# Row fetches by byte offset in a graph network kernel: two pieces per row, and a second step of each eighth batch fetched by SyncE and ScalarE

## The diff under test

The list holds byte offsets (row number times row bytes, computed once on VectorE), one list per table; the tables are viewed as flat bytes, so the register is the offset itself. Each row moves as two pieces with a gap of eight floats between them in the buffer. In stage D the last two steps of the second batch of an octet are fetched, 256 rows per octet: SyncE takes 160 (before 128), ScalarE 96, twelve per slot, issued between its turn of the rows and its turn of the sums. Stage B keeps its 128 rows and their slots.

```diff
-ROWS_D = (19, 19) + (18,) * 5 + (0,)
+ROWS_D = (23,) * 6 + (22, 0)
+ROWS_D_ACT = (12,) * 8
+KV_BYTES, H_BYTES = 8 * HID, 4 * HID
+GAP = 8
...
-        direct_kv, direct_kv_in = cB.take(2 * HID), sem("direct_kv_in")
+        direct_kv, direct_kv_in = cB.take(2, HID + GAP), sem("direct_kv_in")
...
-        direct_h, direct_h_in = cD.take(HID), sem("direct_h_in")
+        direct_h = cD.take(2, 2, HF + GAP)
+        direct_h_in = sem("direct_h_in")
...
+        def row_offsets(eng, tab, o, p0, n, row_bytes):
+
+            if not n:
+                return []
+            return nc.values_load_multi_w_load_instructions(
+                tab[bass.ds(o, 1), p0:p0 + n], engines=[eng], min_val=0, max_val=(N - 1) * row_bytes,
+                skip_runtime_bounds_check_because="edges name nodes")[1]
+
+        def fetch_kv(eng, offsets, p0, done):
+
+            rows_u8 = kv_tab.bitcast(U8).rearrange("n f -> (n f)")
+            for p, offset in enumerate(offsets, p0):
+                eng.dma_start(direct_kv[p:p + 1, :, 0:HID].bitcast(U8),
+                              rows_u8[bass.ds(offset, KV_BYTES)].rearrange("(o t f) -> o t f", o=1, t=2)).then_inc(done, 16)
+
+        def fetch_h(eng, offsets, q0, done):
+
+            rows_u8 = h2_tab.bitcast(U8).rearrange("n f -> (n f)")
+            for q, offset in enumerate(offsets, q0):
+                eng.dma_start(direct_h[q % P:q % P + 1, q // P, :, 0:HF].bitcast(U8),
+                              rows_u8[bass.ds(offset, H_BYTES)].rearrange("(o t f) -> o t f", o=1, t=2)).then_inc(done, 16)
...
-            def fetch(to, tab, numbers, p0, done):
-
-                for p, number in enumerate(numbers, p0):
-                    sp.dma_start(to[p:p + 1, :], tab[bass.ds(number, 1), :]).then_inc(done, 16)
...
-                fetch(direct_h, h2_tab, numbers, sum(ROWS_D[0:r]), direct_h_in)
+                fetch_h(sp, offsets, q0, direct_h_in)
                 if r == 7:
-                    sp.wait_ge(direct_h_in, o * 16 * P + 16 * P)
+                    sp.wait_ge(direct_h_in, o * (32 * P) + 32 * P)
...
-                for b in range(B if first or r != 1 else B - 1):
+                for b in range(B if first or r != 1 else B - 2):
                     gather(rows[k][:, b, :], h2_tab, idx[k][:, b:b + 1], rows_in[k])
...
(ScalarE, slot of stage D)
+                q0 = sum(ROWS_D) + sum(ROWS_D_ACT[0:r])
+                offsets = row_offsets(mybir.EngineType.Activation, direct_h_tab, o, q0, ROWS_D_ACT[r], H_BYTES) if filling else []
...
                     keep1_features(n + 1, 1 - k)
+                if r == 0 and not first and filling:
+                    act.wait_ge(direct_set, (OCTETS + o) * 16)
+                fetch_h(act, offsets, q0, direct_h_in)
...
-            step(nc.vector.tensor_copy(direct_rows[0:OCTETS, :], ps[0:OCTETS, 5, 0:P]))
+            step(nc.vector.tensor_scalar_mul(direct_kv_at[0:OCTETS, :], ps[0:OCTETS, 5, P:2 * P], float(KV_BYTES)))
+            step(nc.vector.tensor_scalar_mul(direct_h_at[0:OCTETS, :], ps[0:OCTETS, 5, 0:2 * P], float(H_BYTES)))
```

More of the change, by code:

```diff
@@ L20 @@
 I32 = mybir.dt.int32
+U8 = mybir.dt.uint8
 ALU = mybir.AluOpType
@@ L60 @@
 ROWS_B = (0, 8) + (20,) * 6
-ROWS_D = (19, 19) + (18,) * 5 + (0,)
-assert BATCHES == 8 * OCTETS + 2 and sum(ROWS_B) == P and sum(ROWS_D) == P
+ROWS_D = (23,) * 6 + (22, 0)
+ROWS_D_ACT = (12,) * 8
+assert BATCHES == 8 * OCTETS + 2 and sum(ROWS_B) == P and sum(ROWS_D) + sum(ROWS_D_ACT) == 2 * P
+KV_BYTES, H_BYTES = 8 * HID, 4 * HID
+GAP = 8
 BPAIRS = BATCHES // 2
@@ L87 @@
 PREP_SAMPLES, PREP_SEARCH, PREP_DIAG = 8, 11, 12
-PREP_COLUMNS, PREP_LIST = 19, 20
+PREP_COLUMNS, PREP_LIST = 20, 22
 PAIR_STEPS = 8
@@ L159, in build @@
         last_tab = dram("last_tab", [NP + 1, 1], I32)
-        direct_tab = dram("direct_tab", [OCTETS, P], I32)
+        direct_kv_tab = dram("direct_kv_tab", [OCTETS, P], I32)
+        direct_h_tab = dram("direct_h_tab", [OCTETS, 2 * P], I32)
         def by_group(tab, g):
@@ L324, in build @@
         disorder = cA.take(1).bitcast(I32)
-        direct_cols = cA.take(OCTETS)
-        direct_rows = cA.take(P).bitcast(I32)
+        direct_cols = cA.two(OCTETS)
+        direct_kv_at = cA.take(P).bitcast(I32)
+        direct_h_at = cA.take(2 * P).bitcast(I32)
         cS = Carve(arena)
@@ L570, in _ @@
             sp.wait_ge(prep, PREP_LIST)
-            sp.dma_start(direct_tab, direct_rows[0:OCTETS, :]).then_inc(direct_listed, 16)
+            sp.dma_start(direct_kv_tab, direct_kv_at[0:OCTETS, :]).then_inc(direct_listed, 16)
+            sp.dma_start(direct_h_tab, direct_h_at[0:OCTETS, :]).then_inc(direct_listed, 16)
             q_rows = by_step(q_edges)
@@ L605, in slot_b @@
                 filling = not (isinstance(o, int) and o == OCTETS)
-                numbers = row_numbers(o, ROWS_B, r) if filling else []
-                p0, ahead = sum(ROWS_B[0:r]), len(numbers) // 2 if r > 1 else 0
-                fetch(direct_kv, kv_tab, numbers[0:ahead], p0, direct_kv_in)
+                p0 = sum(ROWS_B[0:r])
+                offsets = row_offsets(mybir.EngineType.SP, direct_kv_tab, o, p0, ROWS_B[r], KV_BYTES) if filling else []
+                ahead = len(offsets) // 2 if r > 1 else 0
+                fetch_kv(sp, offsets[0:ahead], p0, direct_kv_in)
                 if not (first and r == 0):
@@ L614, in slot_b @@
                     settle(sp)
-                    sp.dma_start(kvb[1][:, B - 1, :], direct_kv).then_inc(direct_set, 16)
+                    sp.dma_start(kvb[1][:, B - 1, :].rearrange("p (t f) -> p t f", t=2), direct_kv[:, :, 0:HID])\
+                        .then_inc(direct_set, 16)
                 if r == 1 and not first and filling:
@@ L618, in slot_b @@
                     settle(sp)
-                fetch(direct_kv, kv_tab, numbers[ahead:], p0 + ahead, direct_kv_in)
-            sp.wait_ge(direct_listed, 16)
+                fetch_kv(sp, offsets[ahead:], p0 + ahead, direct_kv_in)
+            sp.wait_ge(direct_listed, 32)
             octets(sp, slot_b)
@@ L652, in slot_d @@
                 filling = not (isinstance(o, int) and o == OCTETS)
-                numbers = row_numbers(o, ROWS_D, r) if filling else []
+                q0 = sum(ROWS_D[0:r])
+                offsets = row_offsets(mybir.EngineType.SP, direct_h_tab, o, q0, ROWS_D[r], H_BYTES) if filling else []
                 sp.wait_ge(sums_set, n + 1)
@@ L659, in slot_d @@
                     settle(sp)
-                fetch(direct_h, h2_tab, numbers, sum(ROWS_D[0:r]), direct_h_in)
+                fetch_h(sp, offsets, q0, direct_h_in)
                 if r == 7:
-                    sp.wait_ge(direct_h_in, o * 16 * P + 16 * P)
+                    sp.wait_ge(direct_h_in, o * (32 * P) + 32 * P)
                     sp.wait_ge(rows_turned, n + 1)
                     settle(sp)
-                    sp.dma_start(rows[1][:, B - 1, :], direct_h).then_inc(direct_set, 16)
+                    sp.dma_start(rows[1][:, B - 2:B, :].rearrange("p s (t f) -> p s t f", t=2), direct_h[:, :, :, 0:HF])\
+                        .then_inc(direct_set, 16)
             for k in range(2):
@@ L1234, in slot_d @@
                 n, k = o * 8 + r, r % 2
-                act.wait_ge(rows_in[k], o * (4 * BW - 16 * k) + r // 2 * BW + BW)
+                filling = not (isinstance(o, int) and o == OCTETS)
+                q0 = sum(ROWS_D) + sum(ROWS_D_ACT[0:r])
+                offsets = row_offsets(mybir.EngineType.Activation, direct_h_tab, o, q0, ROWS_D_ACT[r], H_BYTES) if filling else []
+                act.wait_ge(rows_in[k], o * (4 * BW - 32 * k) + r // 2 * BW + BW)
                 if r == 1 and not first:
@@ L1324, in _ @@
             pe.wait_ge(prep, PREP_COLUMNS)
-            nc.tensor.matmul(ps[0:OCTETS, 5, 0:P], direct_cols, ident[:], start=True, stop=True).then_inc(direct_ps, 1)
+            for t in range(2):
+                done = nc.tensor.matmul(ps[0:OCTETS, 5, t * P:(t + 1) * P], direct_cols[t], ident[:], start=True, stop=True)
+            done.then_inc(direct_ps, 1)
             pe.wait_ge(chunk_s, 1)
@@ L1626, in _ @@
             step(nc.vector.tensor_scalar(same_pen[:], same_dst[:], -1.0, BIG, ALU.add, ALU.mult))
-            step(nc.vector.tensor_copy(direct_cols, src_all[:, DIRECT_AT:STEPS:8 * B]))
+            for t in range(2):
+                step(nc.vector.tensor_copy(direct_cols[t], src_all[:, DIRECT_AT - 1 + t:STEPS:8 * B]))
             assert steps[0] == PREP_COLUMNS
             dve.wait_ge(direct_ps, 1)
-            step(nc.vector.tensor_copy(direct_rows[0:OCTETS, :], ps[0:OCTETS, 5, 0:P]))
+            step(nc.vector.tensor_scalar_mul(direct_kv_at[0:OCTETS, :], ps[0:OCTETS, 5, P:2 * P], float(KV_BYTES)))
+            step(nc.vector.tensor_scalar_mul(direct_h_at[0:OCTETS, :], ps[0:OCTETS, 5, 0:2 * P], float(H_BYTES)))
             assert steps[0] == PREP_LIST
```

## The program it belongs to

```python
# layer 0: attention over edges, softmax per destination
e = jnp.sum(q[d_all] * k[s_all], axis=-1) / np.sqrt(HD)
p = jnp.exp(e - m[d_all])
alpha = p / z[d_all]
agg = jax.ops.segment_sum(alpha[:, :, None] * v[s_all], d_all, num_segments=n)
...
# layer 1: sum over neighbours
msgs = feat[src]
neigh = jax.ops.segment_sum(msgs, dst, num_segments=feat.shape[0])
h = (1.0 + eps[0]) * feat + neigh
```

## The kernel as it stood

| what | us |
|---|---|
| timed, median of 3 (lowest to highest) | 6632.08 (6618.88 to 6653.2) |
| profiled execution | 6642.9 |
| its span | 6641.1 |
| busy in the span: GpSimd / VectorE / ScalarE / TensorE | 3385.6 / 2759.9 / 2126.1 / 514.6 |
| stage B gathers (L699, 1556): busy, idle before them | 1470.8, 1435.0 |
| stage D gathers (L699, 1556): busy, idle before them | 1468.2, 1313.2 |
| stage B: GpSimd waiting for VectorE's weighing (L1786) | 854.7 |
| stage B: ScalarE waiting for a query load (L1124) | 887.1 |

### Its profile

One profiled execution on the slowest core, in us unless ns is written; L12 is line 12 of the kernel. 1 busy time (PEld: TensorE's weight loads), 2 busy tenths in 40 slices (PEclk: granted clock), 3 DMA queues, 4 the chain that ended last, 5 costly groups with the idle time before them and its releaser, 6 DMA issues.

```text
span 6641.1 us, 31559 instructions
## 1 busy us (share of the span) xinstructions
PE 514.6 (8%) x2379; PEld 363.2 (5%) x2379; DVE 2759.9 (42%) x4388; ACT 2126.1 (32%) x2237; POOL 3385.6 (51%) x3586
## 2 busy tenths in 40 slices
PE   4400000000000000000077000000000000000006
PEld 3300000000000000000055000000000000000003
DVE  7546657666466566665666121211121111211112
ACT  4223333333233233333356232323232222323221
POOL 4664545545445455454443564554555464545535
PEclk8655555555555555555588555555555555555557
DMA  9954444444444444444444222222122222222223
GB/s 362 345 202 150 136 140 163 138 145 155 133 149 139 138 146 155 151 140 150 142 97 102 64 82 66 77 69 85 61 76 79 75 68 71 83 66 77 73 79 107
DMA packets 244282, 819.95 MB, mean 123 GB/s; under 512 B 70089, under 2 KB 103029, under 8 KB 193906
## 3 DMA queue, kind: packets, MB, share of 16 engines
q0 software_dynamic: 142272, 342.22, 18.6%
q1 hardware_dynamic: 87088, 462.32, 18.6%
q10 hardware_dynamic: 14722, 13.70, 0.6%
HBM read 455.00 MB, written 354.21 MB: 122 GB/s over the span
## 4 chain that ended last, share of the span: by engine, by line
SPq 48%; issue 35%; DVE 5%; DMA 4%; PE 4%; ACT 2%; another core or an unknown queue 1%; POOL 1%; ACTq 0%; POOLq 0%; DVEq 0%
SPq L595 31%; SPq L588 13%; DMA q_edges<-arena 3%; DVE arena L1803 1%; PE ps L1370 1%; DMA arena<-q_edges 1%; PE ps L1359 1%; SPq L581 1%; SPq L656 1%; DVE ps L1685 1%; SPq L604 1%; DVE ps L1786 1%; POOL arena L699 1%; ACT ps L1106 1%
## 5 line engine op out<-in xcount | busy, mean ns | idle before, releaser
L699 POOL DMA_INDIRECT arena<-kv_tab,idx x1556 | 1470.8, 945 | 1435.0 <-DVE ps L1786 945.6
L699 POOL DMA_INDIRECT arena<-h_tab,idx x1556 | 1468.2, 944 | 1313.2 <-ACT idx L1246 819.4
L1979 DVE SCALAR_TENSOR_TENSOR ps<-arena,keep,ps 128x128 f32<-128x128 f32 x97 | 42.5, 438 | 2304.3 <-ACT ps L1245 1895.7
L1252 ACT COPY arena<-arena 128x1024 f32<-128x1024 f32 x196 | 364.3, 1925 | 1717.8 <-DMA states<-arena 1628.4
L1140 ACT COPY arena<-arena 128x1024 f32<-128x1024 f32 x196 | 378.1, 1929 | 556.6 <-DVE arena L1803 438.0
L1685 DVE TENSOR_TENSOR_SCAN ps<-arena,ps 128x256 f32<-128x256 f32 (+2 forms) x584 | 502.5, 861 | 1.0 <-issue 0.9
L1678 DVE SCALAR_TENSOR_TENSOR ps<-arena,keep,ps 128x64 f32<-128x64 f32 x194 | 53.7, 277 | 1077.0 <-ACT ps L1106 1032.1
L1803 DVE TENSOR_TENSOR_SCAN arena<-arena,ps 128x1024 f32<-128x1024 f32 x196 | 443.5, 2263 | 9.8 <-remote 5.9
L1245 ACT COPY ps<-arena 128x2048 f32<-128x2048 f32 x97 | 346.7, 3575 | 287.3 <-DMA arena<-arena 156.1
L1987 DVE TENSOR_TENSOR_SCAN arena<-arena,ps 128x1024 f32<-128x1024 f32 x194 | 433.1, 2274 | 9.9
L1106 ACT COPY ps<-arena 128x1024 f32<-128x1024 f32 x196 | 362.1, 1880 | 10.1 <-DMA arena<-q_edges 4.0
(11 more groups left out here) (252 smaller groups left out, 2508.4 us busy)
## 6 DMA issues: line engine op xcount, KB each, us to landing
states<-arena SPq DMA_DIRECT2D x98, 1152.0 KB
q_edges<-arena SPq DMA_DIRECT2D x98, 1024.0 KB
arena<-q_edges SPq DMA_DIRECT2D x98, 1024.0 KB
states<-arena SPq DMA_DIRECT2D x98, 1024.0 KB
arena<-kv_tab,idx POOLq DMA_INDIRECT x1556
arena<-h_tab,idx POOLq DMA_INDIRECT x1556
arena<-kv_tab SPq DMA_DIRECT2D x1536, 1.0 KB
arena<-h_tab SPq DMA_DIRECT2D x1536, 0.5 KB
```

Of the source, the lines that this page charges most:

```text
L699: pool.indirect_dma_start(to, None, tab, bass.IndirectOffsetOnAxis(ap=at, axis=0)).then_inc(done, 16)
L1252: done = nc.scalar.copy(sums_b[k][:, :, half * HF:(half + 1) * HF].rearrange("p b f -> p f b"), run_sums[:, half * HF * B:(half + 1) * HF ...
```

## Expected

SyncE's instruction count was taken to set the pace: 686 us saved less 280 us for added rows made net 406 us, cut to 230 us for more slow fetches, giving 6400 us, range 6050 to 6800.

## On the chip

Slower: a run takes 11.3% more time than it did.

The change made the kernel slower: 7405.96 us (median of 10 runs, 7319.6 to 7484.77) against 6632.45 us (10 runs), a ratio of 1.113 with a 95% interval of 1.1085 to 1.1174. The profiled execution has a span of 7338.6 us. In the experiments the kernel before took 6545.67 us on one chip and 6575.65 on another, so stage times from different traces can differ by some 1% for that alone.

A forecast was written before the change was run, and what follows sets the result against it.

The forecast's parts named there:

- Where the pace is set: SyncE's queue.: Where the change acts, SyncE sets the pace: in the neighbour sum ScalarE waited 1618.8 us for stores issued between its fetches.
- The byte offsets take the fused operation out of each fetch, 686 us off the chain before other effects.: SyncE's fetch line: byte offsets need no multiplication, so one of three instructions goes, a third of 2059 us, 686 us.
- a faster SyncE would fetch more rows while GpSimd gathers: SyncE's fetches: GpSimd gathers more of the time, more fetches fall in slow stretches, so net 406 us shrinks to 230.
- The two pieces per row only change the descriptors; I give them nothing.: Each row's fetch DMA: moving it as two pieces changes only the descriptors, given no time.
- The second step's rows cost 280 us on SyncE.: Neighbour sum: SyncE takes 160 rows per octet instead of 128, 384 more in all, costing 280 us.
- ScalarE's fetches fit in its waits.: Neighbour sum: ScalarE's twelve fetches per batch, about 10 us with their loads, fit in its waits.
- The strongest way to the other side, the fused operation staying.: SyncE's fetches: the fused operation stays, the 384 rows cost the full 365 us, and the time is about 7000 us.

## Looking back

### Why the prediction was wrong

The prediction was 6400 us and faster; the kernel took 7405.96 us, a ratio of 1.113 (1.1085 to 1.1174). **The main cause is the two pieces per row.** With one piece per row and all else of the change kept, the kernel took 6267.68 us, 0.958 of the kernel before; the pieces are worth 15.5 points (hundredths of the time before), or some 1030 us of 6632. The issuing instruction itself grew: on SyncE the DMA's median was 228 ns with one piece and 562 ns with two. In the two traces the DMA instructions of SyncE's 3456 fetches last 1243 us together with one piece and 2032 with two, 789 us more, and those of ScalarE's 1152 fetches 404 and 790. So SyncE's longer instructions cover at most some three quarters of the 1030 us; how the rest splits between ScalarE's instructions and what they hold up was not taken apart. While GpSimd gathered (both fetches started within 1.4 us of a gather's start), the mean distance from one SyncE fetch of the neighbour sum to the next was 1.20 us with one piece and 1.91 with two, so the pieces cost more there than the 334 ns between the medians.

Step by step:

- *Where the pace is set: SyncE's queue.* Right. Byte offsets alone brought attention from 2880 to 2606 us and the neighbour sum from 2762 to 2412, though nothing else of those stages changed (the later figures come from a chip on which the kernel before took 6545.67 us, 1.3% less). But once ScalarE fetches, its queue counts too (below).
- *The byte offsets take the fused operation out of each fetch, 686 us off the chain before other effects.* The mechanism was right: the instruction is absent from the trace after. Alone, with one piece and one fetched step, it gave 6030.54 us, a ratio of 0.918 (0.9117 to 0.9245), or 515 us of the 6545.67 us of that chip. That is less than the gross 686, which came from counting a fetch's three instructions as equal. In the trace of before they are not: over the 3072 fetches the DMA instructions last 1041 us, the fused operations 571 and the moves 556. The prediction also expected that a faster SyncE would fetch more rows while GpSimd gathers, and it did: 1981 of the 3072 fetches started within 1.4 us of a gather's start, before 1522.
- *"The two pieces per row only change the descriptors; I give them nothing."* This is the step that failed: a term put at nothing that measured 15.5 points. The prediction priced a fetch by the number of its instructions and held the DMA instruction at its old length. Two pieces alone, with row numbers and one fetched step as before, took 7153.86 us, 1.084 (1.076 to 1.0921), with the DMA at 562 ns. The trace of before held a warning: the DMA's median was 228 ns, by far the longest of a fetch's three instructions, and that of the operation which the change removes 37.
- *The second step's rows cost 280 us on SyncE.* With one piece, adding the second step took the neighbour sum from 2412 to 2687 us, 275 us more. The size came out, but in part by luck: the prediction gave all of it to SyncE's rows, and with ScalarE fetching the whole second step 1.5 of its 4.0 points stayed.
- *ScalarE's fetches fit in its waits.* Wrong in part. When ScalarE fetched the whole second step and SyncE only its old 128 rows, the ratio was 0.933 with one piece and 1.096 with two, against 0.918 and 1.038 without a second step. In the changed kernel ScalarE waited 1046.8 us at its copy of the sums with nothing shown but its own issuing, before 54.9. ScalarE's fetches stand between its turn of the rows and its copy of the sums, and sixteen of them once took 31.80 us; SyncE's store waits for that copy.
- *The strongest way to the other side, the fused operation staying.* It did not stay; the kernel got slower in another way.

Taken one after the other, three terms make up the result, in points of the kernel before: byte offsets -8.2, the second step +4.0, the two pieces +15.5, which is +11.3. The sizes hold in this order only, as the terms depend on one another: with one fetched step the pieces cost 12.0 points beside byte offsets and 8.4 beside row numbers, and with two pieces the byte offsets give 4.6 points (1.084 less 1.038) and the second step costs 7.5. Without the pieces the forecast of 6400 us would have stood: 0.958 of 6632 is 6353 us. Attention lasted 2885 us against 2880 because two large terms work against each other there: with byte offsets and one piece it took 2606 to 2612 us. That the sums came out equal is partly luck of this trace: the same attention code took 2984 us in the kernel in which ScalarE fetches the whole second step.

The Trainium skill, in "DMA: Bandwidth & Descriptors", section "Issuing engines are not separate DMA queues", says that issuing from several engines saves only the sequencer's time to initiate a DMA, "which is usually small relative to the DMA itself". No run here shows how long the transfer of one such row takes, so whether the issue is small beside it stays open. What the traces show is that with rows of 0.5 and 1 KB, one DMA each, the sequencer's time is the pace: 0.65 us from DMA to DMA in a quiet stretch of the kernel after. Moving rows to ScalarE's sequencer did not free them of it: with SyncE back at its old rows the kernel with two pieces still took 1.096 of the kernel before, against 1.038 without the second step.

Not settled: what makes the slow stretches, in which instructions of some 30 ns take 0.7 us and more. They occur on SyncE's queue in every kernel here and on ScalarE's once it fetches. In the trace of before 586 of SyncE's 660 moves of 0.5 us or more started within 1.4 us of a gather's start, but so did 936 shorter ones. No run here took GpSimd's gathers away, so that the gathers cause them was only argued. Nor is it shown what the DMA instruction does in its additional 334 ns, and as the gap of eight floats came with the pieces in every run, the two are not told apart.

### What to carry to other kernels

Where a queue issues many small DMAs one after another, price the issuing instruction by its form, not only by the number of instructions: a row in two pieces cost two and a half times the issue of a row in one (562 against 228 ns), while an offset in bytes, which spares one register operation per row, gave 8% here with one piece and 4.6 points with two. That an engine has waits does not make work on its queue free: look at what stands behind it in program order. And when a stage with the same work shows no change, take the parts of the change apart before calling them harmless.

### What the hardware showed that was not expected

- The median issue time of a fetch's DMA on SyncE followed the pieces: 228 ns with one and 562 to 572 ns with two, for rows of 0.5 and of 1 KB alike, in bytes and in float32. On ScalarE it was 219 ns with one and 577 to 639 ns with two.
- Removing one 37 ns register operation per row gave 515 us over 3072 rows, 168 ns per row and over four times its median. The trace of before agrees: the 3072 operations last 571 us together, 186 ns each on average, and one in ten takes 0.70 us or more, as one in ten of the DMA instructions does. In the slow stretches a small instruction costs as much as a large one.
